# A decoder layer on one core: score turns issued in pairs, and the routing's running counts added by VectorE

**Profile.** One profiled execution on the slowest core, in us unless ns is written; L12 is line 12 of the kernel. 1 busy time (PEld: TensorE's weight loads), 2 busy tenths in 40 slices (PEclk: granted clock), 3 DMA queues, 4 the chain that ended last, 5 costly groups with the idle time before them and its releaser, 6 DMA issues.

```text
span 1163.3 us, 49417 instructions
## 1 busy us (share of the span) xinstructions
PE 1073.8 (92%) x15536; PEld 834.4 (72%) x15537; DVE 836.5 (72%) x2780; ACT 730.4 (63%) x1555; POOL 628.4 (54%) x1488
## 2 busy tenths in 40 slices
PE   1589999999999999999999999999988399999996
PEld 1356777888888888888888888887767266666664
DVE  4356778888888888888888888887864355555553
ACT  0355776778778778778777777776763044444442
POOL 0334666666676666676666666666642123333333
PEclk9996999999999999999999999999997599999999
DMA  4221201111001001001001001001100222222210
GB/s 97 65 66 58 64 26 27 27 28 29 24 25 32 24 25 32 24 24 33 24 24 33 24 24 33 23 24 28 30 19 16 74 54 63 61 60 64 62 58 5
DMA packets 66669, 44.52 MB, mean 38 GB/s; under 512 B 24135, under 2 KB 61451, under 8 KB 66592
## 3 DMA queue, kind: packets, MB, share of 16 engines
q1 hardware_dynamic: 55856, 30.75, 10.3%
q0 software_dynamic: 5312, 12.18, 3.1%
q10 hardware_dynamic: 5424, 0.59, 0.5%
HBM read 23.96 MB, written 18.29 MB: 36 GB/s over the span
## 4 chain that ended last, share of the span: by engine, by line
PE 87%; issue 4%; POOL 2%; DVE 1%; DMA 1%; SPq 1%; ACT 0%; POOLq 0%; DVEq 0%; ACTq 0%
PE pv L1158 11%; PE scores L1200 6%; PE scores L1045 6%; PE scores L1207 5%; PE ro L1215 5%; PE scores L1306 5%; PE ro L1323 5%; PE scores L1307 5%; PE st L1241 5%; PE scores L1079 4%; PE pj L1181 4%; PE ro L1175 3%; PE ro L1167 3%; PE ro L1226 2%; PE scores L1071 2%
## 5 line engine op out<-in xcount | busy, mean ns | idle before, releaser
L972 ACT ACTIVATE arena<-scores 128x1024 f32<-128x1024 f32 (+1 forms) x256 | 261.9, 1024 | 70.4 <-PE scores L1079 57.7
L661 DVE TENSOR_REDUCE arena<-scores 128x8 f16<-128x1024 f32 (+1 forms) x256 | 254.5, 995 | 28.6 <-PE scores L1053 19.3
L894 ACT ACTIVATE arena<-st 128x128 f16<-128x128 f16 (+2 forms) x256 | 155.1, 606 | 31.8 <-PE st L1263 21.0
L1158 PE MATMUL pv<-arena 128*32 128x128 f32 (+1 forms) x4096 | 144.6, 284 | 2.4 <-ACT arena L972 2.4
L441 POOL TENSOR_TENSOR arena<-arena,neg_half 128x1 f32<-128x1 f32 x192 | 107.3, 559 | 28.7 <-POOL arena L432 10.5
L1158 PEld LDWEIGHTS pv<-arena 128*32 128x32 f32 (+1 forms) x4096 | 108.4, 113 | 18.5 <-ACT arena L972 2.9
L854 DVE SCALAR_TENSOR_TENSOR half_hid<-tanh_s,scores 128x512 f32<-128x512 f32 x70 | 48.2, 688 | 91.0 <-ACT tanh_s L1011 91.0
L668 DVE STREAM_TRANSPOSE arena<-pv 128x256 f32<-128x256 f32 x128 | 57.0, 446 | 57.6 <-PE pv L1158 57.6
L894 ACT ACTIVATE arena<-arena 128x512 f16<-128x512 f32 (+2 forms) x192 | 92.2, 481 | 3.4 <-POOL arena L460 2.0
L1011 ACT ACTIVATE tanh_s<-scores 128x512 f32<-128x512 f32 x70 | 41.8, 598 | 81.8 <-PE scores L1306 81.8
L542 POOL DMA_INDIRECT out_dram<-x_tile x70 | 69.4, 991 | 39.4 <-POOL carried L541 27.0
(11 more groups left out here) (168 smaller groups left out, 2806.9 us busy)
## 6 DMA issues: line engine op xcount, KB each, us to landing
x_tile<-xs SPq DMA_DIRECT2D x70, 129.0 KB, 2.1
arena<-arena SPq DMA_DIRECT2D x512, 4.0 KB
arena<-in_x_dram SPq DMA_DIRECT2D x64, 64.0 KB, 2.2
out_dram<-pay SPq DMA_DIRECT2D x64, 64.0 KB, 2.3
arena<-in_ctx_dram SPq DMA_DIRECT2D x64, 38.5 KB
w_gate<-in_L_ffn_gate_w_dram SPq DMA_DIRECT2D x7, 256.0 KB, 2.7
w_up<-in_L_ffn_up_w_dram SPq DMA_DIRECT2D x7, 256.0 KB, 3.1
w_down<-in_L_ffn_down_w_dram SPq DMA_DIRECT2D x7, 256.0 KB, 3.7
```

Of the source, the lines that this page charges most:

```text
L661: v.tensor_reduce(nmax[:, n, :].rearrange("p (m r s) -> p r m s", r=2, s=SLOT)[:, u, :, 0:HG], pair(s)[:, :, 0:HG * keys].rearrange("p m ( ...
L894: return a.activation(to, of, ACT.Copy)
L972: a.activation(e32[0:rows, 2 * n + u, :], scores[0:rows, 1024 * s:1024 * (s + 1)], ACT.Exp).then_inc(sexp_done[n][u], 1)
L1158: last = t.matmul(pv[SLOT * j:SLOT * (j + 1), 0:2 * P].rearrange("p (c a y) -> p a c y", a=2, y=SLOT)[:, a], vals[0:rows, p, at0:at0 + SLO ...
```

**Starting point.**

- time, median of 3: 1161.48 us (1157.16 to 1161.61)
- profiled execution: time, span: 1165.18 us, 1163.3 us
- TensorE busy: 1073.8 us, 92%
- VectorE busy: 836.5 us, 72%
- ScalarE busy: 730.4 us, 63%
- GpSimd busy: 628.4 us, 54%
- chain that ended last, TensorE's share: 87%

**Task.**

```python
x = x + self_attention(layernorm(x))           # 16 heads of 8, rope, causal mask, softmax
x = x + cross_attention(layernorm(x), ctx)     # 16 heads of 8, softmax over the 77 rows
x = x + ffn(layernorm(x))

def ffn(x):
    probs = softmax(x @ router_w)              # 8 experts
    top1_val, top1_idx = top_1(probs)
    hid = (x @ up_w[e]) * silu(x @ gate_w[e])  # 7 routed experts, 128 -> 512 -> 128
    routed = sum(hid @ down_w[e] where top1_idx == e)
    shared = ((x @ shared_up) * silu(x @ shared_gate)) @ shared_down
    return 2 * top1_val * routed + shared
```

**Modification.** Every engine's `step` has a new order and new lags, and the pipeline is two steps longer (`LAG`). Before, one pair of turns per step was issued alternately: both halves of the self-attention's exponentials. Now there are three: a maximum and an exponential turn of the self-attention twice, and a maximum and an exponential turn of the cross-attention. The shared expert's products go to the other score buffer. The prefix count of the routing was two products, each with an fp32 identity product of `run_base` added in PSUM; now these are the two fp16 products alone, and VectorE adds `run_base` to both.

```diff
-LAG = 15
+LAG = 17
@@ VectorE
+            def place_of(b, p):
+                wait(dve, pos_psum, b + 1)
+                wait(dve, run_ready, b)
+                wait(dve, hot_posed, b)
+                v.tensor_tensor(place[:, :], run_base[:, :], ro[:, 2 * P:2 * P + E], ALU.add).then_inc(placed, 1)
+
+            def run_of(b, p):
+                wait(dve, placed, b + 1)
+                v.tensor_tensor(run_base[:, :], run_base[:, :], ro[:, 2 * P + E:2 * P + 2 * E], ALU.add).then_inc(run_ready, 1)
+
             def hot_pos_of(b, p):
-                wait(dve, pos_psum, b + 1)
+                wait(dve, placed, b + 1)
                 wait(dve, put_ready, b)
-                v.scalar_tensor_tensor(out=hot_pos[:, :], in0=ro[:, 2 * P:2 * P + E], scalar=1.0, in1=hot16[:, p, :],
+                v.scalar_tensor_tensor(out=hot_pos[:, :], in0=place[:, :], scalar=1.0, in1=hot16[:, p, :],
...
-            def run_of(b, p):
-                wait(dve, pos_psum, b + 1)
-                v.tensor_copy(run_base[:, :], ro[:, 2 * P + E:2 * P + 2 * E]).then_inc(run_ready, 1)
...
@@ VectorE's step (the maxima, of all that moved)
-                at(i, p, 5, row_max, 0, 1, 0)
-                at(i, p, 5, row_max, 0, 0, 1)
-                at(i, p, 7, row_max, 1, 1, 1)
-                at(i, p, 7, row_max, 1, 0, 0)
+                at(i, p, 8, row_max, 1, 0, 1)
+                at(i, p, 4, row_max, 0, 1, 0)
+                at(i, p, 4, row_max, 0, 0, 0)
+                at(i, p, 7, row_max, 1, 1, 0)
...
@@ TensorE
             def positions(b, p, now, *before):
                 wait(pe, hot_ready, b + 1)
-                wait(pe, run_ready, b)
                 turn(pe, b, now, *before)
-                for n, before_in in enumerate((earlier, ones16)):
-                    cols = ro[:, 2 * P + n * E:2 * P + (n + 1) * E]
-                    t.matmul(cols, before_in[:, :], hot16[:, p, :], start=True, stop=False)
-                    last = t.matmul(cols, id32[:, :], run_base[:, :], start=False, stop=True)
-                last.then_inc(pos_psum, 1)
+                t.matmul(ro[:, 2 * P:2 * P + E], earlier[:, :], hot16[:, p, :], start=True, stop=True)
+                t.matmul(ro[:, 2 * P + E:2 * P + 2 * E], ones16[:, :], hot16[:, p, :], start=True,
+                         stop=True).then_inc(pos_psum, 1)
...
@@ TensorE's step (the score turns and the shared expert, of all that moved)
-                at(i, p, 11, shared_gate, 1, ((smax_done[0][0], 6),), (sexp_done[0][0], 5), (sexp_done[1][0], 2), (smax_done[1][1], 3), (sh_hid, 0))
-                at(i, p, 9, cross_for_exp, 1, 0, ((smax_done[0][1], 4),), (sexp_done[0][1], 3), (smax_done[1][0], 1), (sexp_done[1][1], 0))
-                at(i, p, 8, cross_for_max, 1, 1, ((sh_hid, -2),), (smax_done[0][0], 3), (sexp_done[0][0], 2), (sexp_done[1][0], -1), (smax_done[1][1], 0))
-                at(i, p, 9, cross_for_exp, 0, 1, ((smax_done[1][1], 2),), (sh_hid, -1), (smax_done[0][0], 4), (sexp_done[0][0], 3), (sexp_done[1][0], 0))
-                at(i, p, 8, cross_for_max, 0, 0, ((sexp_done[1][1], 0),), (smax_done[0][1], 3), (sexp_done[0][1], 2), (smax_done[1][0], 0))
-                two_turns(i, p, self_exp, 6, 0, 1, (((sexp_done[1][0], -2),), (smax_done[1][1], -1), (sh_hid, -4), (smax_done[0][0], 1), (sexp_done[0][0], 0)),
-                          self_exp, 6, 1, 0, (((smax_done[1][0], -1),), (sexp_done[1][1], -2), (smax_done[0][1], 1), (sexp_done[0][1], 0)))
-                at(i, p, 5, self_for_max, 1, 0, ((sexp_done[0][1], 0),), (smax_done[1][0], -2), (sexp_done[1][1], -3), (smax_done[0][1], 0))
-                at(i, p, 5, self_for_max, 0, 1, ((sexp_done[0][0], 0),), (sexp_done[1][0], -3), (smax_done[1][1], -2), (sh_hid, -5), (smax_done[0][0], 0))
+                two_turns(i, p, self_max, 7, 0, 0, (((smax_done[0][1], 1),), (sh_hid, -7), (smax_done[1][1], -3), (smax_done[0][0], 0)),
+                          self_exp, 8, 1, 1, (((sexp_done[0][0], 1),), (sexp_done[1][1], -3), (smax_done[1][0], -2), (sexp_done[1][0], -3), (sexp_done[0][1], 0)))
+                two_turns(i, p, cross_max, 10, 1, 0, (((smax_done[0][0], 4),), (smax_done[0][1], 4), (sh_hid, -4), (smax_done[1][1], 0)),
+                          cross_exp, 11, 0, 1, (((sexp_done[0][1], 4),), (sexp_done[0][0], 4), (sexp_done[1][1], 0), (smax_done[1][0], 1), (sexp_done[1][0], 0)))
+                at(i, p, 10, cross_for_max, 0, 1, ((sexp_done[1][0], 0),), (sexp_done[0][1], 3), (sexp_done[0][0], 3), (sexp_done[1][1], -1), (smax_done[1][0], 0))
+                at(i, p, 14, shared_gate, 0, ((smax_done[1][1], 5),), (smax_done[0][0], 8), (smax_done[0][1], 8), (sh_hid, 0))
+                at(i, p, 11, cross_for_exp, 1, 1, ((smax_done[1][0], 2),), (sexp_done[1][0], 1), (sexp_done[0][1], 4), (sexp_done[0][0], 4), (sexp_done[1][1], 0))
+                two_turns(i, p, self_exp, 7, 0, 1, (((sexp_done[1][1], -3),), (smax_done[1][0], -2), (sexp_done[1][0], -3), (sexp_done[0][1], 0), (sexp_done[0][0], 0)),
+                          self_max, 6, 1, 0, (((sh_hid, -7),), (smax_done[1][1], -3), (smax_done[0][0], 0), (smax_done[0][1], 0)))
...
```

More of the change, by code:

```diff
@@ L159, in decoder_layer @@
         hot_pos = sb("hot_pos", [P, E])
+        place = sb("place", [P, E])
         put_f = sb("put_f", [P, 1])
@@ L244, in decoder_layer @@
         marked = sem("marked"); mark_topped = sem("mark_topped"); hot_ready = sem("hot_ready")
-        pos_psum = sem("pos_psum"); hot_posed = sem("hot_posed"); put_ready = sem("put_ready"); run_ready = sem("run_ready")
+        pos_psum = sem("pos_psum"); hot_posed = sem("hot_posed"); placed = sem("placed"); put_ready = sem("put_ready"); run_ready = sem("run_ready")
         token_ready = sem("token_ready")
@@ L387, in step @@
             def step(i, p):
[L388 to L392, removed]
+                at(i, p, 8, load_ctx)
+                at(i, p, 10, rows_of_max, 1)
+                at(i, p, 4, load_x)
+                at(i, p, 15, base_out)
+                at(i, p, 6, rows_of_max, 0)
             def step_and_weights(i, p):
@@ L514, in step @@
             def step(i, p):
+                at(i, p, 7, add_out_bias, 0)
+                at(i, p, 15, ln3_shift_of)
+                at(i, p, 17, scatter)
+                at(i, p, 11, q2_low)
                 at(i, p, 11, k2_low)
[L516 to L521, removed]
                 at(i, p, 7, ln_rstd_of, 0)
-                at(i, p, 13, ln3_shift_of)
+                at(i, p, 10, add_out_bias, 1)
                 at(i, p, 10, ln_rstd_of, 1)
[L525 to L529, removed]
+                at(i, p, 13, scaled, 1)
+                at(i, p, 7, rope_add)
+                at(i, p, 7, rope_bias_in)
+                at(i, p, 15, token_of)
+                at(i, p, 9, scaled, 0)
+                at(i, p, 7, qk_low)
+                at(i, p, 14, ln_rstd_of, 2)
             run(pool, step)
@@ L763, in half_of @@
                 wait(dve, sh_hid, b)
-                v.scalar_tensor_tensor(out=half_hid[:, 0, :], in0=tanh_s[:, 0, :], scalar=1.0, in1=scores[:, 1024 * 1:1024 * 1 + F],
+                v.scalar_tensor_tensor(out=half_hid[:, 0, :], in0=tanh_s[:, 0, :], scalar=1.0, in1=scores[:, 1024 * 0:1024 * 0 + F],
                                        op0=ALU.add, op1=ALU.mult).then_inc(sh_half, 1)
@@ L770, in hidden_of @@
                 wait(dve, sh_psum, b)
-                v.tensor_tensor(hidT[:, 0, :], half_hid[:, 0, :], scores[:, 1024 * 1 + 512:1024 * 1 + 512 + F],
+                v.tensor_tensor(hidT[:, 0, :], half_hid[:, 0, :], scores[:, 1024 * 0 + 512:1024 * 0 + 512 + F],
                                 ALU.mult).then_inc(sh_hid, 1)
@@ L780, in step @@
             def step(i, p):
-                at(i, p, 11, marks_of)
+                at(i, p, 12, logits_copy)
+                at(i, p, 6, turned, 0)
+                at(i, p, 10, turned_back, 1)
+                at(i, p, 6, recip, 0)
+                at(i, p, 8, row_max, 1, 0, 1)
+                at(i, p, 12, top_of)
+                at(i, p, 10, add_cross)
+                at(i, p, 6, turned_back, 0)
+                at(i, p, 12, marks_of)
+                at(i, p, 3, ln_stats_of, 0)
+                at(i, p, 13, place_of)
@@ L782, in step @@
+                at(i, p, 12, mark_top_of)
+                at(i, p, 13, run_of)
+                at(i, p, 13, hot_pos_of)
+                at(i, p, 12, half_of)
+                at(i, p, 7, q2_bias)
+                at(i, p, 13, put_of)
+                at(i, p, 12, hidden_of)
+                at(i, p, 6, add_attention)
+                at(i, p, 7, k2_bias)
+                at(i, p, 6, ln_stats_of, 1)
+                at(i, p, 10, ln_stats_of, 2)
+                at(i, p, 12, hot_of)
                 at(i, p, 9, turned, 1)
-                at(i, p, 11, mark_top_of)
+                at(i, p, 4, row_max, 0, 1, 0)
@@ L784, in step @@
                 at(i, p, 9, recip, 1)
-                at(i, p, 5, row_max, 0, 1, 0)
-                at(i, p, 7, q2_bias)
```

(93 more changed lines are left out.)

**Estimate beforehand.** The prediction took TensorE to set the loop's pace, with VectorE nearly full after the change. From 1161 us it took 55 us for shorter steps and added 10 us for longer ramps: 1116 us, range 1080 to 1165 us.

**Effect.** New time over old: 1.1009, so slower.

| | before | after |
|---|---|---|
| time, median | 1161.86 us (1157.16 to 1165.06, 10 runs) | 1278.96 us (1270.95 to 1283.91, 10 runs) |
| ratio, with 95% interval | | 1.1009 [1.0978, 1.1039] |
| span of the profiled execution | 1163.3 us | 1274.3 us |
| TensorE, VectorE busy | 1073.8, 836.5 us | 1056.2, 838.0 us |

The kernel became 10% slower.

What follows compares the result with a forecast made beforehand.

Steps and rivals of the forecast that it cites:

- The step that failed: Loop: TensorE, always busy, sets the step of 12.5 us; the change takes off 1.25 us, which would leave 11.25 us.
- some waits for VectorE's maxima: Loop: VectorE 98% busy in a step of 11.25 us, so TensorE waits in places and the step ends near 11.6 us.
- the 0.4 us per step that the forecast counted: Routing's prefix count: the two fp32 identity products, 0.37 us each with overlap, go; counted as 0.4 us per step.
- costs TensorE what a single turn costs: Score products: a pair takes 0.63 us, one turn 0.62 us; saves 0.6 us on self turns, 0.25 us on cross turns.
- The forecast of 11.6 us: Length of a loop step after the change: 0.9 us less, times about 62 full steps, 55 us.
- A pair waits for the later of its two buffers: Slower side: each of three pairs loses 0.5 us, step back at 12.5 us or above, about 1175 us; chance of slower 0.16.
- VectorE as the new limit: Loop: one more addition, about 0.16 us, raises VectorE's step to about 11.0 us, 98% busy in 11.25 us.
- Longer ramps at both ends: Start and end of the pipeline: two more steps of lag lengthen ramp-up and ramp-down by an estimated 10 us.

**Why the prediction was wrong.**

The forecast was 1116 us, 45 us faster; measured were 1279 us, 117 us slower.

The main cause of the slowdown is a wait that the new order closed into a ring. Each block's rows are sent to their experts by a DMA, the scatter, from one of two row buffers. ScalarE may write the next block's row buffer only when the scatter of two blocks earlier has landed, 2.6 to 5.2 us after its start. Before, ScalarE came to that instruction 4.6 us after the scatter's start; in the new order it came there while the scatter was under way (1.7 us after its start in a calm step), waited 107.9 us in all, and everything behind it up to the next scatter waited too. With nothing but the row numbers and the scatter moved forward in VectorE's and GpSimd's queues the changed kernel took 1178.9 us, and with buffers of its own for ScalarE, so that it need not wait for the scatter, 1174.1 us: 100 and 105 of the 117 us.

- The step that failed: the forecast took the step's length from TensorE's work, 12.5 us less 1.25 us, and added only some waits for VectorE's maxima; the wait for the scatter it put at nothing. In the changed kernel TensorE stood idle for 27 of 200 us, and the wait for the scatter was worth 105 us. Nor did all of TensorE's work count before: it was shown busy for 200.00 of 200 us, but some of that work lay in the shadow of another engine. The routing's half of the change alone, in the old order, lowered TensorE's busy time from 200.00 to 192.94 us in 200 us, near the 0.4 us per step that the forecast counted, and the kernel took 1165.0 us, ratio 1.0022 [0.9998, 1.0047]: the next cross-attention turn had been waiting for VectorE's product of the shared expert all along, and the identity products had only filled that time.
- A pair (two turns of score products, each into its own buffer, issued alternately) costs TensorE what a single turn costs, so that pairs save 0.85 us per step. The first half holds: a pair took 0.55 us to the next product, a turn alone 0.56 us. The saving came nearly as counted, but it was no gain: in the changed kernel with buffers of its own for ScalarE, TensorE was busy for 181.59 of 200 us, 11.5 us per step against 12.5 us before, where the forecast counted 1.25 us less in all; and the step took 12.66 us. Issuing the turns singly in that kernel raised TensorE's work by 0.6 us and left the step at 12.62 us. The forecast of 11.6 us was never reached.
- A pair waits for the later of its two buffers. This was named as the way to the slower side, at 1175 us, and it is real: issuing the pairs as single turns in the changed kernel gave 1227.3 us, 52 us less. The size was off, since the forecast saw the pair by itself and not in a ring: a pair holds VectorE's maximum back behind ScalarE's exponential, which waits for the scatter. Without the wait for the scatter, kernels with and without pairs took 1174.1 and 1169.2 us, not resolved from each other. So the two causes do not add up: 52 us for the pairs and 105 us for the wait, each removed alone, and 110 us with both removed.
- VectorE as the new limit: not so. It was busy for 159.77 of 200 us in the changed kernel, less than the 173.37 us before. That TensorE would wait for its maxima in places came true: 0.7 us per step in front of the cross-attention's pair, also with the wait for the scatter removed.
- Longer ramps at both ends, 10 us: the first scatter came 11.3 us later, and what follows the last one took as long as before. The size was near, though it was an estimate without a working.
- What the forecast did not look at was DMA. The kernel before waited for the scatter only three times, 7.6 us in all, in its last four blocks, and the order of ScalarE's and GpSimd's pieces against it was not read.

Most of the loss lies in 19 of the 63 steps from one scatter to the next, which took 14.7 us or more, 17.2 us on average against 12.5 us before. There the ring and TensorE's clock act together. In the step from 876.8 to 896.4 us the scatter had landed only 5.2 us after its start, and TensorE stood waiting for 3.44 us for the exponential that this held up; then its granted clock was 0.50 from 879 to 888 us, its lower level of 1.2 GHz, and the 32 products of a block's values took 1.86 us instead of 1.01 us. In a step from 532.8 us on, TensorE waited for 1.02 us and 0.69 us, and from 537 to 543 us its granted clock was 0.50. The Trainium skill, "TensorE: Matmul & The Clock Gate", section "HAM oscillation — how this bites in real kernels", describes a kernel in which waits for a DMA between bursts of products bring the lower clock, and the next burst starts slow. This trace agrees, with waits for a DMA that reach TensorE through ScalarE. That the clock is a consequence and not the first cause rests on this order of events and on two kernels: with the scatter moved forward 7 such steps were left, and with ScalarE's own buffers 4. What the clock alone cost is not separated.

What stays open: why the landing took 5.1 us and more in two slow steps. In the one of 871.5 us the load of a block of x and the store of 64 KB of output began 0.5 and 1.0 us after the scatter, and the three landed after 4.3, 4.4 and 5.2 us; in the calm step of 503.3 us they began 1.8 and 2.4 us after it and landed after 2.1, 1.7 and 2.7 us. That they hold each other up is not shown: at 211.5 us the load began 0.3 us after the scatter, which landed after 3.3 us. Open too is what keeps the new order at 12.3 to 12.7 us per step with the wait for the scatter shortened or removed, beyond the waits for VectorE's maxima. The last 1 to 1.5% over the kernel before were not taken apart further.

**What to carry to other kernels.**

When an order is changed, list every buffer that a DMA must have read before an engine may write it again, and read from the trace how long after the DMA's start that engine comes to it: here, with a landing after about 2.7 us, 4.6 us were enough and 1.7 us were not. An engine that is always busy in the profile can still be filling time that another wait has reserved, so look ahead from the instruction that is to go to the next wait, and check that it ends earlier too. Issuing two groups together ties their waits together: here that cost 52 us while one of the two waits was long, and it gained nothing measurable once that wait was gone.

**What was not expected of the hardware.**

The scatter of 128 rows (129 KB) landed 2.6 to 3.7 us after its start between 200 and 800 us of the kernel before, but two in a row took 5.2 and 5.1 us in the slow steps of the changed kernel. The Trainium skill, "DMA: Bandwidth & Descriptors", section "Anatomy of one DMA — SWDGE (gpsimd) path", gives a fixed cost of about 2.0 us, most of it the confirmation that the data have landed; the 2.6 us here, which hold the moving of the data too, agree with it, and the 5.2 us are not explained by it.

Two turns of score products that use different groups of the array's rows overlap in part even when they are issued one after the other: 0.79 us for both to the next product, against 0.56 us for one alone and 0.55 us for two issued alternately. So issuing them alternately is worth 0.24 us where they stand side by side, and about 0.56 us where they stood apart.
